# An attention and expert layer: the last projection without row moves, the first four FFN chunks divided over four groups, twelve maxima chunks in phase 1

### Which function is being tuned?

```python
xn = layernorm(x)                                   # x: 8 x 1024 x 256, float32
# attention: 16 heads of 16
q, k, v = split(xn @ w_qkv)                         # per head
a = softmax(where(causal, q @ k.T / sqrt(256), -1e30)) @ v
att = a.reshape(8, 1024, 256) @ w_o
# FFN: 8 experts, top 2, capacity 1024, hidden 1024
logits = relu(xn @ rw1 + rb1) @ rw2 + rb2
vals, ids = top_k(logits, 2); probs = softmax(vals)
disp = rows of xn, by expert and place (places beyond 1024 dropped)
eo = relu(disp @ ew1 + eb1) @ ew2 + eb2             # per expert
ffn = sum over the two choices of eo[ids, place] * probs
out = x + att + ffn
```

### What was edited?

- The last group's late queries (group 31, 512 rows): the projection of all other heads (V2, V3, from `early_pass`) lies in that group's slots, with W0; the last four heads are multiplied as they stand in `att[1]` with rows of w_o laid out to match (`wth`, `wtl`), in the same PSUM banks. The 512 rows of `out` are read into `wstage`, summed by VectorE and written plainly.
- The FFN passes of chunks 0 to 3 are divided over groups 0 to 3 as 28, 124, 124 and 128 (before 104, 100, 100, 100).
- Blocks 14 and 15 also make maxima chunks, the first twelve of group 1; group 0 then makes the other 36 in its slots 0 to 35.
- The bias copy of VectorE goes ahead of the second block's statistics, and TensorE no longer waits for it; w2 of expert 0 is split from slot 32 on instead of 36; the last two scatters of FFN rows no longer wait for one another.

```diff
+        FIRST = [(c, k) for c in range(4) for k in ("H0", "H1", "H2", "H3", "S0", "T", "S1")]
+        FIRST = [(0, "T")] + [(c + 1, k) if k == "T" else (c, k) for c, k in FIRST]
+        FIRST_AT = (0, 3, 12, 20, len(FIRST))
         def parts_of(u):
-            b, g = u // NG, u % NG
-            first = ["P"] if u == 0 else []
-            wo = WO_AT[g] if b else []
-            nxt = ["T"] if u + 1 < U else []
-            return first + ["H0", "H1", "H2", "H3"] + wo + ["S0"] + nxt + ["S1"]
-        USES = [(u, k) for u in range(U) for k in parts_of(u)] + [(U, f"W{r}") for r in range(4)]
+            if u < NG:
+                return FIRST[FIRST_AT[u]:FIRST_AT[u + 1]]
+            wo = [(u, k) for k in WO_AT[u % NG]]
+            mine = [(u, f"H{r}") for r in range(4)] + wo + [(u, "S0")]
+            if u == U - 1:
+                return mine + [(u, "S1"), (U, "V2"), (U, "V3"), (U, "W0")]
+            return mine + [(u + 1, "T"), (u, "S1")]
+        USES = [key for u in range(U) for key in parts_of(u) if key[1][0] != "V"] + [(U, "W1")]
...
-        FFN0 = 35
+        CHUNK0, FFN0 = 36, 40
...
+            if u == 0:
+                assert total == WORK["T"] + 3 * (NS * HG - FFN0)
+                return parts, [WORK["T"] if slot == CHUNK0 else 3 if slot >= FFN0 else 0 for slot in range(NS * HG)]
...
-        EARLY = list(range(6, 14))
+        EARLY = list(range(6, 16))
+        AHEAD = 6 * len(EARLY) - NS * HG
+        def w2_slots(b):
+            return ((4, 5, 6, 7), (5, 9, 13, 17)) if b else ((32, 33, 34, 35), (33, 34, 36, 37))
+        def ahead(u, slot):
+            return slot + (AHEAD if u == 0 else 0)
... sync
-            pack(U - 1, 1)
+            late_rows = out[B - 1, T // 2:T, :].rearrange("(k p) c -> p k c", p=P)
+            sp.wait_ge(added, add_done(ADD[(U - 1, "S1")]))
+            sp.wait_ge(w2_split, 4 * B)
+            sp.dma_start(wstage[:, 0:4 * C].rearrange("p (k c) -> p k c", c=C), late_rows).then_inc(tail_rows, 16)
+            for i in range(2):
+                sp.wait_ge(tail_sum, i + 1)
+                sp.dma_start(late_rows[:, 2 * i:2 * i + 2, :],
+                             wstage[:, 2 * C * i:2 * C * (i + 1)].rearrange("p (k c) -> p k c", c=C)
+                             ).then_inc(tail_out, 16)
... scalar
-            for r in range(4):
-                if r == 2:
-                    high_att(B - 1, 1, 1, 64 + 64 * U)
-                part(U, f"W{r}")
+            part(U, "W1")
+            act.wait_ge(f_ready, f_full(U - 1, "S1"))
+            for i in range(2):
+                act.wait_ge(att_done, 2 + 2 * U + i)
+                nc.scalar.activation(hh[:, i, :], att[1][:, CH * i:CH * (i + 1)], ACT.Copy).then_inc(tail_hi, 1)
... vector
+            for i in range(2):
+                dve.wait_ge(tail_hi, i + 1)
+                nc.vector.tensor_tensor(hl[:, i, :], att[1][:, CH * i:CH * (i + 1)], hh[:, i, :].bitcast(F32),
+                                        ALU.subtract).then_inc(tail_split, 1)
+            dve.wait_ge(tail_rows, 16)
+            for i in range(2):
+                dve.wait_ge(tail_full, i + 1)
+                rows = wstage[:, 2 * C * i:2 * C * (i + 1)]
+                nc.vector.tensor_tensor(rows, tail_bank(2 + i)[:, :], rows, ALU.add).then_inc(tail_sum, 1)
... tensor
+            def early_pass(r, i):
+                t, gg, n = i // 6, i // 3 % 2, i % 3
+                ts = slice(P * (2 * r + t), P * (2 * r + t + 1))
+                rows = slice(0, P if gg == 0 else P // 2)
+                ah, al, bh, bl = atth[rows, gg, ts], attl[rows, gg, ts], woh[rows, gg, :], wol[rows, gg, :]
+                a, b_ = ((ah, bh), (ah, bl), (al, bh))[n]
+                return mm(tail_bank(r)[:, C * t:C * (t + 1)], a, b_, start=(i == 0), stop=False,
+                          skip_group_check=True)
+            def late_pass(r, i):
+                t, n = i // 3, i % 3
+                ts = slice(P * t, P * (t + 1))
+                ah, al = hh[:, r - 2, ts], hl[:, r - 2, ts]
+                a, b_ = ((ah, wth[:, :]), (ah, wtl[:, :]), (al, wth[:, :]))[n]
+                return mm(tail_bank(r)[:, C * t:C * (t + 1)], a, b_, start=False, stop=(n == 2), skip_group_check=True)
...
-            for r in range(4):
-                part(U, f"W{r}", 0, WORK["W"])
+            part(U, "W1", 0, WORK["W"])
+            pe.wait_ge(s_tail_w, 16 * 2 * HG)
+            for r in (2, 3):
+                pe.wait_ge(tail_split, r - 1)
+                for i in range(6):
+                    o = late_pass(r, i)
+                o.then_inc(tail_full, 1)
```

More of the change, by code:

```diff
@@ L87, in layer_kernel @@
         wol = sb("wol", [P, KC, C], F32R)
+        wth = sb("wth", [P, C], F32R)
+        wtl = sb("wtl", [P, C], F32R)
         biasT = sb("biasT", [P, 9 * MH])
@@ L248, in layer_kernel @@
         added = sem("rows_added")
+        s_tail_w = sem("w_o_rows_of_last_heads")
+        tail_hi = sem("last_att_hi")
+        tail_split = sem("last_att_split")
+        tail_full = sem("last_projection_full")
+        tail_rows = sem("out_rows_read")
+        tail_sum = sem("out_rows_summed")
+        tail_out = sem("out_rows_written")
         ringG = banks[0:4]
@@ L344, in plan @@
             parts = parts_of(u)
-            total = sum(WORK[k[0]] for k in parts)
+            total = sum(WORK[k[0]] for _, k in parts)
+            if u == 0:
+                assert total == WORK["T"] + 3 * (NS * HG - FFN0)
+                return parts, [WORK["T"] if slot == CHUNK0 else 3 if slot >= FFN0 else 0 for slot in range(NS * HG)]
             own, others = [], []
@@ L353, in plan @@
                 others.append(max(vec, 0.8 + 2.2 * n2 / 256))
-            first = FFN0 if u == 0 else 0
-            if u == 0:
-                total -= WORK["P"]
             level = 0.0
             while True:
-                fill = [max(0, round(max(o, level) - w)) if slot >= first else 0
-                        for slot, (o, w) in enumerate(zip(others, own))]
+                fill = [max(0, round(max(o, level) - w)) for o, w in zip(others, own)]
                 if sum(fill) >= total:
@@ L375, in schedule @@
             parts, fill = plan(u)
-            m_at = {k: a for k, a in M_AT.items() if k == "M1" or u + 1 < U}
+            m_at = {(u, k): a for k, a in M_AT.items() if k == "M1" or u + 1 < U}
             slots, ends, k, done = [], dict(m_at), 0, 0
@@ L397, in after, with wo_rows, tail_bank @@
         def after(u, slot, kinds, lag):
-            return [k for k, z in SCHEDULE[u][1].items() if k[0] in kinds and slot == z + lag]
+            return [key for key, z in SCHEDULE[u][1].items() if key[1][0] in kinds and slot == z + lag]
         def unended(u, kinds, lag):
-            return [k for k, z in SCHEDULE[u][1].items() if k[0] in kinds and NS * HG <= z + lag]
+            return [key for key, z in SCHEDULE[u][1].items() if key[1][0] in kinds and NS * HG <= z + lag]
         def att_value(b, gg, c):
[L407 to L412, removed]
+            late = {(1, 1): 3, (1, 0): 4} if b == B - 1 else {(1, 0): 3, (1, 1): 4}
+            return 4 * b + {(0, 0): 1, (0, 1): 2, **late}[gg, c]
+        def wo_rows(r):
             return wob[r % 2][:, :, :]
-        EARLY = list(range(6, 14))
+        def tail_bank(r):
+            return bS1[r - 2]
+        EARLY = list(range(6, 16))
+        AHEAD = 6 * len(EARLY) - NS * HG
         LAST_ROWS = (3, 7, 11, 15)
@@ L534, in _ @@
                     load_v(0, 0, 0)
+                if n == 5:
+                    for j in range(HG):
+                        rows = slice(DH * (HG + j), DH * (HG + j + 1))
+                        sp.dma_start(wth[32 * j:32 * j + DH, :].bitcast(F32), woh[rows, KC - 1, :].bitcast(F32)).then_inc(s_tail_w, 16)
+                        sp.dma_start(wtl[32 * j:32 * j + DH, :].bitcast(F32), wol[rows, KC - 1, :].bitcast(F32)).then_inc(s_tail_w, 16)
                 if n == NB - 2:
@@ L582, in _ @@
                                  ).then_inc(eb2_ld, 16)
-                    if u == 0:
-                        sp.wait_ge(w1_split, 4)
-                        load_w2(0)
+                if u == 0:
+                    sp.wait_ge(w1_split, 4)
+                    load_w2(0)
                 if g == 1 and b + 1 < B:
@@ L666, in _ @@
             nc.gpsimd.tensor_tensor(wol[:, :, :], wos[:, :, :], woh[:, :, :].bitcast(F32), ALU.subtract)
+            nc.gpsimd.memset(wth[:, :].bitcast(F32), 0.0)
+            nc.gpsimd.memset(wtl[:, :].bitcast(F32), 0.0)
             for i in range(4):
@@ L706, in mask, with low_att @@
                                         ).then_inc(masked, 1)
-            def low_att(b, gg, c):
+            def low_att(b, gg, c, rows=P):
                 pool.wait_ge(att_hi, att_value(b, gg, c))
                 q = slice(512 * c, 512 * (c + 1))
-                nc.gpsimd.tensor_tensor(attl[:, gg, q], attc[:, gg, q], atth[:, gg, q].bitcast(F32), ALU.subtract
-                                        ).then_inc(att_split, 1)
```

(133 more changed lines are left out.)

36 lines of the change are left out of this document (18 added, 18 removed).

### What does the profiler show before the change?

How to read it: one execution, slowest core, us unless ns; L and a number is a source line. 1 busy time by engine, 2 the same in 40 slices (tenths; PEclk the granted TensorE clock), 3 DMA queues, 4 the chain that set the end, 5 groups by cost and what they waited for, 6 DMA issues and landing times.

```text
span 1803.5 us, 35679 instructions
## 1 busy us (share of the span) xinstructions
PE 1720.1 (95%) x12065; PEld 1100.4 (61%) x12065; DVE 1383.7 (77%) x4047; ACT 1157.9 (64%) x2425; POOL 825.0 (46%) x822
## 2 busy tenths in 40 slices
PE   6995999998899999999999999999999999999996
PEld 5874877774455566556555665665565556556654
DVE  6654788766588888888888888888888888888871
ACT  4542545455576777776777677776776677677764
POOL 5652555555433543443444434443533444344443
PEclk9997999998899999999999999999999999999998
DMA  9676555445144555455454545454555445444512
GB/s 323 220 170 200 174 177 167 151 140 142 46 104 68 105 80 103 79 96 95 77 92 75 101 75 101 78 106 77 98 95 96 86 69 101 75 89 78 89 28 36
DMA packets 158598, 196.76 MB, mean 109 GB/s; under 512 B 26619, under 2 KB 133507, under 8 KB 158288
## 3 DMA queue, kind: packets, MB, share of 16 engines
q1 hardware_dynamic: 134192, 172.63, 42.4%
q0 software_dynamic: 24224, 21.85, 8.1%
HBM read 112.80 MB, written 93.91 MB: 115 GB/s over the span
## 4 chain that ended last, share of the span: by engine, by line
PE 82%; DVE 5%; DMA 3%; ACT 3%; issue 3%; SPq 2%; POOL 1%; DVEq 0%; ACTq 0%; POOLq 0%
PE bank L1270 20%; PE bank L1402 15%; PE bank L1423 14%; PE bank L1304 13%; PE bank L1274 6%; PE bank L1275 5%; PE bank L1276 5%; DVE bank L1121 2%; DMA xd<-disp 2%; PE bank L1366 2%; SPq L470 2%; DMA xb<-in_L_attn_x_dram 1%; ACT pt L880 1%; ACT hf L899 1%; PE bank L1283 1%
## 5 line engine op out<-in xcount | busy, mean ns | idle before, releaser
L880 ACT ACTIVATE pt<-bank 128x512 f32<-128x512 f32 (+3 forms) x1536 | 746.0, 493 | 395.1 <-PE bank L1402 367.8
L1121 DVE CUSTOM_DVE_ANT_0 bank<-bank,causal 128x128 f32<-128x128 f32 (+3 forms) x1024 | 502.8, 498 | 180.1 <-PE bank L1304 166.1
L1402 PE MATMUL bank<-qs,ks 98*128 98x512 bf16 (+3 forms) x1536 | 519.3, 338 | 11.2 <-ACT pt L880 6.7
L1304 PE MATMUL bank<-ks,qs 96*128 96x512 bf16 (+3 forms) x1536 | 503.0, 330 | 15.3 <-DVE mxA L1121 6.6
L1124 DVE TENSOR_REDUCE mxB<-bank 128x1 f32<-128x512 f32 x512 | 348.6, 688 | 49.4 <-PE bank L1304 42.6
L1402 PEld LDWEIGHTS bank<-qs,ks 98*128 98x128 bf16 x1536 | 148.6, 97 | 305.8 <-ACT pt L880 217.3
L704 POOL TENSOR_SCALAR_AFFINE_SELECT pt<-pt 128x512 f32<-128x512 f32 x256 | 168.8, 660 | 353.0 <-ACT pt L880 352.7
L1423 PE MATMUL bank<-pt,vh 128*32 128x512 f32 (+3 forms) x3072 | 329.3, 501 | 0.6 <-POOL pt L704 0.6
L726 POOL TENSOR_TENSOR hl<-hf,hh 128x512 fp32r<-128x512 f32 x128 | 163.8, 1279 | 132.3 <-ACT hh L923 132.3
L1304 PEld LDWEIGHTS bank<-ks,qs 96*128 96x128 bf16 x1536 | 150.3, 99 | 50.4 <-DVE mxA L1121 16.9
L1270 PE MATMUL bank<-w2h,hl 128*128 128x256 f32 x512 | 178.4, 348 | 0.0
(11 more groups left out here) (156 smaller groups left out, 3107.5 us busy)
## 6 DMA issues: line engine op xcount, KB each, us to landing
qk_parts<-qst SPq DMA_DIRECT2D x64, 384.0 KB, 2.6
ks<-qk_parts SPq DMA_DIRECT2D x192, 128.0 KB, 4.4
qs<-qk_parts SPq DMA_DIRECT2D x192, 128.0 KB, 7.1
v_ones<-vst SPq DMA_DIRECT2D x64, 256.0 KB
wstage<-in_L_ffn_ew_dram SPq DMA_DIRECT2D x16, 1024.0 KB, 8.5
vh<-v_ones SPq DMA_DIRECT2D x32, 512.0 KB, 3.7
disp<-fill SPq DMA_DIRECT2D x8, 1088.0 KB, 11.9
xd<-disp SPq DMA_DIRECT2D x32, 272.0 KB, 8.6
```

The costliest lines, as they stand in the source:

```text
L880: nc.scalar.activation(pt[s % 2][:, j, 0:nq], bS2[j % 2][:, 0:nq], ACT.Exp, scale=RS).then_inc(exp_done, 1)
L1121: nc.vector.tensor_tensor_reduce(bank, bank, causal[:, 512 - nk:512], 1.0, LOWEST, ALU.add, ALU.max, accum_out=dst).then_inc(s1_max, 1)
L1304: o = mm(bank[:, 0:nk], qs[g][0:KR, qt // 4, j, P * (qt % 4):P * (qt % 4 + 1)], ks[g][0:KR, kc, j, 0:nk], start=True, stop=True)
L1402: o = mm(bank[:, 0:nq], ks[g][0:KR + MROWS, kt // 4, j, P * (kt % 4):P * (kt % 4 + 1)], qs[g][0:KR + MROWS, c, j, q0 - 512 * c:512], start ...
```

### What were the times without the change?

| | |
|---|---|
| time, median of 3 runs | 1801.69 us (1801.31 to 1805.88) |
| the profiled execution | 1805.22 us, its span 1803.5 us |
| granted TensorE clock, mean | 0.984 of full speed |
| busy: PE, DVE, ACT, POOL | 95%, 77%, 64%, 46% of the span |
| chain that ended last, by engine | PE 82%, DVE 5%, DMA 3%, ACT 3%, issue 3%, SP queue 2% |
| maxima chunk: matmul (line 1304), masked maximum (line 1121) | 330 ns mean, 498 ns mean |

### What did the forecast say?

The prediction took TensorE and what feeds it to set the end where the change acts. It summed 1801.7 - 22 + 6 + 2.5 - 9 - 1 to about 1778 us, range 1768 to 1791 us.

### Did it help?

The kernel needs nearly the same time, 0.48% less.

The changed kernel takes 1793.46 us (median of 6 runs, 1793.12 to 1794.62) against 1802.32 us (6 runs, 1800.78 to 1805.88): ratio 0.9952, 95% interval 0.9941 to 0.9964, or 6.5 to 10.6 us less. The profiled execution took 1794.62 us, its span is 1792.9 us. That of the kernel before took 1805.22 us, 2.9 us above its median, so the traces show a larger difference (10.6 us) than the times (8.7 us). The forecast was 24 us less.

What follows compares the result with a forecast made beforehand.

Steps and rivals of the forecast that it cites:

- group 0 would save 22 us: Phase 2, group 0, last thirteen slots: 32 us falls to about 10 us as 76 FFN passes leave, 22 us saved.
- Groups 1 to 3 would pay 6 us for 76 passes: Phase 2, groups 1 to 3: TensorE nearly full, so two thirds of the moved passes' time is charged, 6 us.
- The maxima chunks would cost phase 1 2.5 us: Phase 1, blocks 14 and 15: twelve chunks at about 0.2 us of TensorE each, 2.5 us added.
- group 0's vector work would hardly change: Phase 2, group 0: VectorE's work stays nearly the same despite the twelve chunks made earlier; no size given.
- The earlier bias copy might give 1 us: Phase 1, first blocks: moving VectorE's bias copy earlier may save 1 us.
- The end would save 9 us net: After the last transpose: 20.6 us becomes some 7 us, 36 passes cost the last group 4 us; net 9 us saved.
- The way to the other side: Group 0, held by transfers and maxima rows, still ends near 500 us; total about 1805 us; chance of slower 0.03.

### Why was the prediction wrong?

The direction was right and the size was not: 24 us were forecast, 8.7 us (6.5 to 10.6) came. The main cause of what was measured: two gains of like size, the shorter end, without row moves and with a plain write (put alone into the kernel before: 6.1 us less, ratio 0.9966, 0.9956 to 0.9977) and the division of the FFN, which moves 76 passes of group 0 to groups 1 to 3 (alone: 6.3 us less, 0.9965, 0.9956 to 0.9975), of which the other two parts, the twelve maxima chunks in phase 1 and the earlier bias copy, took some back. Without these two the kernel was 13.9 us faster than before (0.9923, 0.9907 to 0.9939), with them 8.7 us (0.9952, 0.9941 to 0.9964): 5 us by the ratios, a difference that is uncertain by some microseconds; the traces account for about 3 of them.

- **The step that failed: group 0 would save 22 us.** The forecast took 32 us for the last thirteen slots, from the first FFN pass at 467.05 us to an attention step at 499.26 us, which it took for group 0's closing one, and left 10 of them. Counting the score matmuls (line 1402) in the trace shows that group 1 had begun at 492.86 us: group 0's closing attention step (line 1423) was the one at 493.94 us, in group 1's second slot, and the step at 499 us was group 1's own first. TensorE's rows of the kernel before:

```profile
492.86 0.39 PE L1402 MATMUL bank<-qs,ks 98*128 98x512 bf16 x1
493.94 0.43 PE L1423 MATMUL bank<-pt,vh 128*32 128x128 f32 x8
499.19 1.07 PE L1423 MATMUL bank<-pt,vh 128*32 128x512 f32 x8
```

 The FFN passes lie in the last twelve slots by that count, and these took 26.4 us, not 32. They became 8.7 us, near the 10 us that were left for them: 17.6 us saved there. The first 36 slots, for which the forecast had no change, became 2.2 us longer (35.8 to 38.0), at a mean clock of 0.78 against 0.81. The two parts by the stretches of the kernel before:

```profile
430.74:466.50 35.76, 29.00 (x157) 8.04 (x157) 28.66 (x89) 20.70 (x42) 17.75 (x19) 0.81 0.60 137
466.50:492.86 26.36, 21.97 (x152) 16.75 (x149) 9.19 (x28) 12.16 (x29) 13.99 (x13) 0.87 0.03 4
```

 and of the changed kernel:

```profile
435.85:473.80 37.95, 31.10 (x153) 8.19 (x154) 28.08 (x84) 21.32 (x44) 19.63 (x20) 0.78 0.54 129
473.80:482.52 8.72, 8.13 (x65) 4.87 (x64) 1.44 (x4) 6.56 (x18) 5.55 (x7) 1.00 0.01 2
```

 Altogether group 0 gave 15.4 us, 6.6 short of the forecast: the largest single miss. The 2.2 us go with the clock, not with the work: with only the bias copy back in its old place, group 0 has the same work, its first 36 slots had a mean clock of 0.86 and took 35.5 us, and it was 17.8 us shorter than in the kernel before, still 4 short of the forecast (what was to be saved began 5.6 us smaller, and 1.2 us less of it was left):

```profile
434.52:470.05 35.53, 28.07 (x153) 7.71 (x153) 28.28 (x84) 21.05 (x44) 19.59 (x20) 0.86 0.62 138
470.05:478.84 8.79, 8.21 (x68) 4.93 (x65) 1.50 (x4) 6.62 (x19) 5.60 (x7) 1.00 0.01 2
```

- **Groups 1 to 3 would pay 6 us for 76 passes** (two thirds of 0.12 us each): they paid 7.8 us, 0.103 us a pass. They took 131.13 to 131.23 us in all six traces of kernels with the division. The discount of a third was the error: TensorE was busy 120.67 of 123.32 us there before (97.8%), so there was hardly room, and its busy time rose with the passes, by 8.1 us. "Trainium Kernel Development and Optimization" of the Trainium skill ("Performance Expectations") calls matmul busy time a bad measure of how near a kernel is to its peak, as matmuls are pipelined, and names two good ones: the share of the peak arithmetic rate and the busy share of weight loads. That last share was 57% (70.48 us) and, read as room for more passes, would have shown much; a pass that cost 0.103 of its 0.12 us shows little, so for this question the measurement sides with the matmul busy share.
- **The maxima chunks would cost phase 1 2.5 us**: nearly right. The step from block 14's transposes to the start of phase 2 went from 62.2 to 65.2 us, +3.0. That group 0's vector work would hardly change was wrong: VectorE was busy 29.52 us there instead of 37.85. It gave little back: the last twelve slots of group 0, all at the full clock, took 8.7 to 8.8 us in the three traces with the division and these chunks and 10.1 to 10.2 us in the three with the division and without them, about 1.4 us. With only the chunks left out of the changed kernel:

```profile
467.77:477.94 10.17, 10.06 (x80) 5.89 (x77) 8.26 (x25) 6.51 (x18) 5.67 (x7) 1.00 0.01 2
```

 The first 36 slots differ with the clock: 35.5, 35.5 and 38.0 us with the chunks (0.86, 0.86, 0.78), 35.8, 36.6 and 38.6 us without (0.81, 0.81, 0.73). So the net loss by the traces is about 1.6 us, if the chunks change nothing in these slots; in time, leaving them out saved 2.5 us more by the ratios (0.9938 against 0.9952), with intervals that overlap.
- **The earlier bias copy might give 1 us**: it cost 1.5 us by the traces. TensorE started its first block 2.4 us earlier, waited 3.34 us for the second block's normalized rows, whose time hadn't changed, and paid with 3.4 us at half clock; with the old order put back it waited 0.86 us and the clock stayed at 2.4 GHz.
- **The end would save 9 us net**: right by the traces. The 36 passes made group 31 4.2 us longer (4 forecast), and the last stretch fell from 22.55 to 9.52 us. Of that, the plain sum carries 3 to 3.5 us: with accumulating writes put back the stretch was 13.05 us, against 9.5 to 10.1 us in the five kernels without them.
- **The way to the other side that the forecast named**, group 0 held by transfers and maxima rows and still ending near 500 us, didn't come: it ended at 482.5 us (before, at 492.9 us, not near 500).

By the traces the forecast's sum of -23.5 us became -10.6 us: 6.6 us in group 0, 1.8 in groups 1 to 3, 2.5 in the bias copy, 0.5 in the chunks, and 1.5 spread over the end, other blocks and groups. What stays open: the end alone saved 8.6 us in its own two stretches but 6.1 us in time. Its 12 runs spread over 9 us; the three with a mean granted clock of 0.990 took 1790.9 to 1794.5 us, the one with 0.985 took 1799.96 us, which points to the stretches at the low clock, but no run isolates them.

### What carries over to other kernels?

Before a stretch of a trace is priced, fix its bounds by counting an instruction that every stage has a known number of (here 48 score matmuls a group); two rows of a chain don't say which stage they are in. Work moved out of a stalled stage into full ones is worth the difference: 15.4 us out, 7.8 us in. Starting TensorE earlier was no gain where its next input came at the same time as ever: the idle time only moved, and it cost clock (3.34 us idle, then 3.4 us at 1.2 GHz).

### What was not expected of the hardware?

An idle time of 3.3 to 3.6 us on TensorE was followed by 3.4 us at 1.2 GHz in each of the three kernels that had it at that place, and in none of the five with the bias copy's old order, where the idle time was at most 0.9 us. In all eight traces TensorE is idle for 3.2 us at the end of phase 1, and stretches at 1.2 GHz follow in group 0; their sum differs from kernel to kernel, also where the work is the same. Group 0 with the division and the chunks took 44.3 us with 10.2 us at 1.2 GHz in two kernels and 46.7 us with 17.1 us in the third. One trace was taken of each kernel, so what decides this sum isn't shown. A plain 256 KB write landed in 2.9 us from SyncE's queue, an accumulating one to the same rows in 5.0 us from GpSimd's.
